# GpSimd instead of VectorE computes the low part of a unit's last state in a recurrent stage

## The chip, the cores and the metric

The program runs on one core of a Trainium2 chip. TensorE (PE) multiplies matrices and loads its weights on a parallel path (PEld), VectorE (DVE) and ScalarE (ACT) work element by element, GpSimd (POOL) does the same with programmable cores, and SyncE (SP) issues DMAs. The engines run on their own and wait for one another through semaphores. The metric is the device time of one execution in microseconds (us).

## The reference

Eight graphs of 2048 nodes with 128 features pass through four layers; each layer normalises `x`, applies a graph network and adds the result to `x`. The change lies in the third layer only. After two products with the adjacency matrix, it runs LSTMs over short windows of nodes:

```python
for p in range(1, MAX_SKIP + 1):          # 1 to 4
    nw = Tv // p
    wins = h[:, :nw * p, :].reshape(Bv * nw, p, Hd)
    last = _lstm_last(Wih[p - 1], Whh[p - 1], bih[p - 1], bhh[p - 1], wins)
    idx = jnp.arange(nw) * p + (p - 1)
    h = h.at[:, idx, :].set(last.reshape(Bv, nw, Hd))
```

A window of `p` nodes takes `p` LSTM steps. The last hidden state overwrites the node at the window's end, and the next `p` reads it.

## The kernel before

The stages run one after the other: preparation, a product, attention, two products, `recurrences`, a product, a perceptron. Here only `recurrences` matters.

It takes the eight graphs in four pairs (pair 0 to 3); within a pair the two graphs are batch 0 and batch 1 (`k` in the code). Nodes lie along the free dimension (2048 columns), so that one LSTM step over many windows is one **unit** of up to 512 columns. There are 18 units: 0 to 3 are the windows of one node, 4 to 7 those of two, 8 to 13 those of three (340 or 344 columns), 14 to 17 those of four. A unit that is the last step of its windows writes the new state into `hx`; these are units 0, 1, 2, 3, 5, 7, 10, 13 and 17. The others hand their state `st` to the next unit.

Every matmul operand is split into a rounded part `hi` and a rest `lo`, and a product is three matmuls (hi with hi, lo with hi, hi with lo). So each unit and batch does this:

- PE: the x part (L1747, L1752), which reads `raw` in units 0 to 3 and `hx` after that, and the h part (L1761), which reads `st`. The wait ahead of the x part names, through `unit.source`, the unit whose low part must be there.
- ACT: sigmoid or tanh of the gates (L1620), and tanh of the cell (L1629).
- DVE: the cell (L1667, or L1672 to L1676), then `hi` (L1691), the full state (L1692) and `lo` (L1696), the last behind waits for the first two.

The order on each engine is written out by hand, unit by unit, batch 0 and batch 1 in turn; in units whose x part is ready early (0 to 4, 6, 8, 11 and 14) DVE does the output of one batch behind the first cell instruction of the other. Between the units of pair i, DVE measures the results of pair i-1 (L139, during units 0 to 7), GpSimd takes the power for their layer norm (L163, L165), and ACT normalises them (L175).

GpSimd has one more task: the low part of the next pair's input, `raw_lo`, one instruction of 2048 columns for each batch (L1595). ACT makes the high part (L1640) behind unit 9 for batch 0 and behind unit 16 for batch 1, and GpSimd, which is idle then, starts at once. SP reloads `raw` behind it. PE transposes the result at the end of a pair (L1776).

Of the kernel before, what the change touches and what calls it, by code (L numbers as in the profile page):

```python
# [4 lines left out]
F32 = mybir.dt.float32  # L5
# [80 lines left out]
class Program:  # L86
# [18 lines left out]
    def sems(self, name, n=2):  # L105
        return [self.sem(f"{name}{k}") for k in range(n)]
# [1292 lines left out]
def lstm_units():  # L1399

    block = lambda s: RESIDUE_AT[s] * 512
    units = [Unit(1, 0, 512, [block(s)], 512, 512, -1) for s in range(SKIP)]
    for first in (0, 2):
        for q in range(2):
            units.append(Unit(2, q, 512, [block(first + q)], 512, 512, first + q))
    piece = lambda m: block(m % SKIP) + THIRD_AT[m // SKIP]
    for g, length, kept, sources in ((2, 170, 170, (5, 7, 7)), (0, 172, 171, (7, 5, 5))):
        for q in range(3):
            units.append(Unit(3, q, 2 * length, [piece(3 * g + q), piece(3 * g + 3 + q)], length, kept,
                              sources[q]))  # L1410
    for q in range(SKIP):
        units.append(Unit(4, q, 512, [block(q)], 512, 512, (10, 13, 13, 10)[q]))
    return units


def runs_of(tile, starts, length):

    if len(starts) == 1:
        return tile[:, starts[0]:starts[0] + length]
    first = tile[:, starts[0]:starts[0] + 1]  # L1420
    return bass.AP(first.tensor, first.offset, [list(first.ap[0]), [starts[1] - starts[0], 2], [1, length]])
# [9 lines left out]
def recurrences(prog, io, keep, weights):  # L1431
# [10 lines left out]
    with ExitStack() as ctx:  # L1442
# [26 lines left out]
        h_in, raw_high, raw_split = sems("h_in"), sems("raw_high"), sems("raw_split")  # L1469
        summed, activated = sems("summed"), sems("activated")  # L1470
        own, cell_ready, squashed = sems("own"), sems("cell_ready"), sems("squashed")
        state, high, low = sems("state"), sems("high"), sems("low")
        x_in, x_out = sems("x_in"), sems("x_out")
        turned, x_done, h_done, h_out, last_out = (sem(s) for s in (
            "turned", "x_done", "h_done", "h_out", "last_out"))
# [39 lines left out]
        NRAW = sum(u.p == 1 for u in units)  # L1515
        SPLIT = {NRAW + 5: 0, NRAW + 12: 1}
        NL = NU - 1

        PARTS = [(t, t + 4) for t in range(0, T, 4)]
        MEASURE = {n: (n // 4, PARTS[n % 4]) for n in range(8)}  # L1520
# [65 lines left out]
        @block.gpsimd  # L1586
        def _(pool):
            ln.pool_setup(pool)

            def split_next(i):  # L1590

                for k in pair:
                    pool.wait_ge(summed[k], i * NG + before[NRAW])
                    pool.wait_ge(raw_high[k], i + 2)
                    pool.tensor_tensor(raw_lo[k][:, :], raw[k][:, :], raw_hi[k][:, :].bitcast(F32),  # L1595
                                       ALU.subtract).then_inc(raw_split[k], 1)

            split_next(0)
            for b in range(2):
                ln.pool(pool, b, h_done, b > 0)  # L1600
            split_next(1)
            with pool.Fori(2, NPAIR - 1) as i:
                for k in pair:
                    ln.pool(pool, i * 2 - 2 + k, h_done, True)
                split_next(i)
            for b in range(B - 4, B):
                ln.pool(pool, b, h_done, True)

        @block.scalar
        def _(act):  # L1610
# [48 lines left out]
        def _(dve):  # L1659
# [18 lines left out]
            def output(i, n, k):  # L1678
                unit = units[n]
                o, c = gate[k][:, 3, 0:unit.size], tc[k][:, 0:unit.size]  # L1680
                if unit.last:
                    o, c = halves_of(o, unit, unit.kept), halves_of(c, unit, unit.kept)
                    h, hi, lo = (runs_of(t[k], unit.runs, unit.kept) for t in (hx, hx_hi, hx_lo))
                else:
                    h, hi, lo = (t[k][:, 0:unit.size] for t in (st, st_hi, st_lo))
                if n == 0 and later(i):
                    dve.wait_ge(summed[k], i * NG)
                dve.wait_ge(activated[k], i * NG + before[n + 1])
                dve.wait_ge(squashed[k], i * NU + n + 1)
                if n < NL:  # L1690
                    dve.tensor_tensor(hi, o, c, ALU.mult).then_inc(high[k], 1)  # L1691
                dve.tensor_tensor(h, o, c, ALU.mult).then_inc(state[k], 1)  # L1692
                if n < NL:
                    dve.wait_ge(high[k], i * NL + n + 1)
                    dve.wait_ge(state[k], i * NU + n + 1)
                    dve.tensor_tensor(lo, h, hi.bitcast(F32), ALU.subtract).then_inc(low[k], 1)  # L1696
# [30 lines left out]
        def _(pe):  # L1727
            def gates_of(i, n, k):
                unit = units[n]
                p, q, size = unit.p, unit.q, unit.size  # L1730
                if n == 0:
                    pe.wait_ge(raw_split[k], i + 1)
                elif p > 1:
                    pe.wait_ge(low[k], i * NL + unit.source + 1)
                x_hi, x_lo = (raw_hi, raw_lo) if p == 1 else (hx_hi, hx_lo)
                x_parts = [(w_hi, x_hi), (w_hi, x_lo), (w_lo, x_hi)]
                h_parts = [(w_hi, st_hi), (w_hi, st_lo), (w_lo, st_hi)]
                if n == 0:
                    if later(i):
                        pe.wait_ge(x_done, i * 2 - 1 + k)  # L1740
                else:
                    pe.wait_ge(activated[k], i * NG + before[n])
                for g in gates[n]:
                    for m, (w, h) in enumerate(x_parts):
                        wg = w[:, 0, p - 1, g * D:(g + 1) * D]
                        if unit.rising:
                            last = pe.matmul(halves_of(ps[k][:, g, 0:size], unit, unit.length), wg,  # L1747
                                             runs_of(h[k], unit.runs, unit.length), start=(m == 0),
                                             stop=(q == 0 and m == 2))
                            continue  # L1750
                        for r, at in enumerate(unit.runs):
                            last = pe.matmul(ps[k][:, g, r * unit.length:(r + 1) * unit.length], wg,  # L1752
                                             h[k][:, at:at + unit.length], start=(m == 0 and r == 0),
                                             stop=(q == 0 and m == 2), skip_group_check=True)
                    if q == 0:
                        last.then_inc(summed[k], 1)
                if q:
                    pe.wait_ge(low[k], i * NL + n)
                    for g in gates[n]:
                        for m, (w, h) in enumerate(h_parts):  # L1760
                            last = pe.matmul(ps[k][:, g, 0:size], w[:, 1, p - 1, g * D:(g + 1) * D],  # L1761
                                             h[k][:, 0:size], start=False, stop=(m == 2),
                                             skip_group_check=not unit.rising)
                        last.then_inc(summed[k], 1)
# [224 lines left out]
```

## Time and profile before

| | us |
|---|---|
| three runs | 3371.41, 3378.92, 3380.02 (median 3378.92) |
| the profiled execution, its own time | 3374.21 |
| its span in the trace | 3372.0 |
| of this, the four pairs of the recurrent stage | about 2174 to 2773 |

The span begins with the first instruction and ends with the last; 2.2 us of the execution lie around it. Clock shares in the trace (PEclk) are shares of TensorE's full speed: 1.00 is 2.4 GHz, 0.50 is 1.2 GHz. A wait in brackets behind a row is the idle time of that engine just before the instruction, and who ended it.

### The profile page before, as it was taken

What the parts mean: (1) busy time and instruction counts of PE and PEld (TensorE: products, weight loads), DVE (VectorE), ACT (ScalarE), POOL (GpSimd) and SP (SyncE); (2) the same over time, 40 slices, a digit from 0 to 9 for tenths busy, and PEclk for the clock granted to TensorE, in tenths of its full rate; (3) what the DMA queues carried; (4) which work ended last, traced back from release to release, by engine and by line L of the source; (5) the groups of instructions that cost most, each with busy time, mean ns of one, the idle gap of its engine ahead of it and who ended that gap; (6) DMA issues with size and microseconds to landing.
All of it is one profiled execution on the core that took longest, in us unless ns stands there. A gap on an engine that the chain in (4) does not pass through costs nothing. (4 is left out here: it accounts for less than half of the span.)

```text
span 3372.0 us, 39977 instructions
## 1 busy us (share of the span) xinstructions
PE 2826.8 (84%) x14962; PEld 2369.5 (70%) x14962; DVE 1708.4 (51%) x2868; ACT 1273.6 (38%) x2136; POOL 222.4 (7%) x121
## 2 busy tenths in 40 slices
PE   1328999859899994999979999698989885999977
PEld 1216888759899993788867878576768674777743
DVE  3874454456767663222232222388787874333336
ACT  3763222245555553111121111266767664111115
POOL 0220111100000100000000000001000000000000
PEclk8558999979999996999989999899999997999979
DMA  7875333231322224111132111301121025223238
GB/s 293 291 264 201 131 122 139 89 132 39 109 67 63 76 56 157 70 57 63 68 144 82 56 63 67 119 13 38 26 75 50 26 63 189 93 94 118 100 129 315
DMA packets 237887, 366.34 MB, mean 109 GB/s; under 512 B 8752, under 2 KB 190272, under 8 KB 216896
## 3 DMA queue, kind: packets, MB, share of 16 engines
q1 hardware_dynamic: 235456, 360.51, 31.2%
q10 hardware_dynamic: 2304, 4.20, 0.3%
q8 instruction: 73, 1.20, 0.2%
q14 instruction: 54, 0.44, 0.0%
HBM read 226.12 MB, written 138.55 MB: 108 GB/s over the span
## 5 line engine op out<-in xcount | busy, mean ns | idle before, releaser
L1040 PE MATMUL n_acc<-n_hb,n_p 128*128 128x129 f32 x4096 | 484.5, 281 | 47.5 <-DVE n_u L998 30.9
L1040 PEld LDWEIGHTS n_acc<-n_hb,n_p 128*128 128x128 f32 x4096 | 478.4, 197 | 49.0 <-issue 28.5
L679 PE MATMUL l_acc<-l_g_hi,l_a_hi 128*128 128x512 f32 x1024 | 336.1, 410 | 86.7 <-DVE l_g_lo L587 80.7
L1620 ACT ACTIVATE r_gate<-r_ps,r_bias 128x512 f32<-128x512 f32 (+2 forms) x504 | 296.7, 638 | 108.4 <-PE r_ps L1761 76.8
L982 DVE SCALAR_TENSOR_TENSOR n_p<-n_e,n_cols,c_mT 128x2048 f32<-128x2048 f32 x128 | 296.0, 2346 | 81.9 <-ACT n_e L952 59.8
L679 PE MATMUL l_acc<-l_g_lo,l_a_hi 128*128 128x512 f32 x1024 | 318.7, 393 | 0.0
L679 PE MATMUL l_acc<-l_g_hi,l_a_lo 128*128 128x512 f32 x1024 | 317.6, 391 | 0.0
L679 PEld LDWEIGHTS l_acc<-l_g_hi,l_a_hi 128*128 128x128 f32 x1024 | 189.4, 190 | 140.4 <-issue 90.8
L952 ACT ACTIVATE n_e<-n_row,n_cols 128x2048 f32<-128x2048 f32 x128 | 260.1, 2083 | 26.8 <-DVE n_p L982 15.3
L534 ACT ACTIVATE l_a_hi<-l_a_raw 128x2048 fp32r<-128x2048 f32 x32 | 61.3, 1917 | 495.2 <-DMA l_a_raw<-adjT 327.1
L679 PEld LDWEIGHTS l_acc<-l_g_hi,l_a_lo 128*128 128x128 f32 x1024 | 193.8, 189 | 41.7
L679 PEld LDWEIGHTS l_acc<-l_g_lo,l_a_hi 128*128 128x128 f32 x1024 | 193.8, 189 | 41.8
L679 PE MATMUL l2a_acc<-l2a_g_hi,l2a_a_hi 128*128 128x512 f32 x512 | 163.5, 401 | 49.4 <-DVE l2a_g_lo L585 45.6
L398 PE MATMUL p_pt<-k_ident,stage 128*128 128x128 f32 x256 | 60.9, 418 | 161.4 <-ACT at L310 115.7
L679 PE MATMUL l2b_acc<-l2b_g_hi,l2b_a_hi 128*128 128x512 f32 x512 | 167.2, 408 | 22.2 <-DMA l2b_rsrow<-rsrow 16.6
L398 PEld LDWEIGHTS p_pt<-k_ident,stage 128*128 128x128 f32 x256 | 49.3, 220 | 172.9 <-ACT at L310 109.8
L679 PE MATMUL l2a_acc<-l2a_g_lo,l2a_a_hi 128*128 128x512 f32 x512 | 159.2, 392 | 0.0
L679 PE MATMUL l2a_acc<-l2a_g_hi,l2a_a_lo 128*128 128x512 f32 x512 | 159.1, 392 | 0.0
L679 PE MATMUL l2b_acc<-l2b_g_lo,l2b_a_hi 128*128 128x512 f32 x512 | 158.6, 391 | 0.0
L679 PE MATMUL l2b_acc<-l2b_g_hi,l2b_a_lo 128*128 128x512 f32 x512 | 158.2, 390 | 0.0
L1747 PE MATMUL r_ps<-r_hx_hi,r_w_hi 128*128 128x512 f32 (+2 forms) x376 | 141.8, 377 | 18.1 <-ACT r_gate L1620 14.0
L577 DVE TENSOR_TENSOR l_a_lo<-l_a_raw,l_a_hi 128x2048 fp32r<-128x2048 f32 x32 | 73.2, 2289 | 147.4 <-ACT l_a_hi L534 147.4
(239 smaller groups left out, 4831.3 us busy)
## 6 DMA issues: line engine op xcount, KB each, us to landing
l_ht<-h SPq DMA_DIRECT2D x48, 512.0 KB, 6.8
a_sb<-in_adj_dram SPq DMA_DIRECT2D x16, 1024.0 KB, 21.7
adjT<-at SPq DMA_DIRECT2D x16, 1024.0 KB, 4.3
anorm<-an SPq DMA_DIRECT2D x16, 1024.0 KB, 3.9
l_a_raw<-anorm SPq DMA_DIRECT2D x16, 1024.0 KB, 6.3
l2a_a_raw<-adjT SPq DMA_DIRECT2D x16, 1024.0 KB, 5.2
l2b_a_raw<-adjT SPq DMA_DIRECT2D x16, 1024.0 KB, 5.8
l_a_raw<-adjT SPq DMA_DIRECT2D x16, 1024.0 KB, 6.5
```

The source lines that it names most:

```text
L398: last = pe.transpose(pt[:, h, c], stage[:, t.par, h * HALF + c], ident[:, :])
L534: act.activation(a_hi[:, t.par], a_raw[:, :, :], ACT.Copy).then_inc(a_high, 1)
L577: dve.tensor_tensor(a_lo[:, t.par], a_raw[:, :, :], a_hi[:, t.par].bitcast(F32), ALU.subtract).then_inc(a_low, 1)
L679: last = pe.matmul(acc[:, t.par, c * 512:(c + 1) * 512], lhs[:, t.par, s], rhs[:, s, c * 512:(c + 1) * 512], start=(s == 0 and lhs is a_hi ...
L952: act.activation(e[:, j % DEPTH], row[:, b.par], ACT.Relu, bias=cols[:, b.par, 1, j:j + 1], scale=cols[:, b.par, 2, j:j + 1]).then_inc(rai ...
L982: dve.scalar_tensor_tensor(pr[:, j % DEPTH].rearrange("p (c i) -> p c i", i=P), e[:, j % DEPTH].rearrange("p (c i) -> p c i", i=P), cols[: ...
L1040: last = pe.matmul(acc[:, k, o:o + D + 1], pr[:, j % DEPTH, t * P:(t + 1) * P], hb[:, b.par, j], start=(j == 0 and o == 0), stop=(j == T - 1),
L1620: act.activation(gate[k][:, g, 0:size], ps[k][:, g, 0:size], ACT.Tanh if g == 2 else ACT.Sigmoid, bias=bias[:, 2, units[n].p - 1, g:g + 1] ...
L1747: last = pe.matmul(halves_of(ps[k][:, g, 0:size], unit, unit.length), wg, runs_of(h[k], unit.runs, unit.length), start=(m == 0), stop=(q = ...
```

## The change

DVE no longer computes `lo` in a unit that is a last step. GpSimd does, for the units in `ends` (0, 1, 2, 3, 5, 7, 10, 13), each behind a wait for `hi` and the full state, and reports through a new semaphore pair, `rest_set`. PE waits for `rest_set` ahead of an x part and for `low`, which now counts only the units that are no last step, ahead of an h part. The source of unit 12 becomes unit 10. GpSimd's whole program in this stage is written out in the order of the units, so that the layer norm stands at units 4 and 9, and the two `raw_lo` at units 14 and 17.

```diff
-    for g, length, kept, sources in ((2, 170, 170, (5, 7, 7)), (0, 172, 171, (7, 5, 5))):
+    for g, length, kept, sources in ((2, 170, 170, (5, 7, 7)), (0, 172, 171, (7, 10, 5))):
...
+        ends = [n for n in range(NL) if units[n].last]
+        NE, NI = len(ends), NL - len(ends)
...
+            def rest_of(i, n, k):
+
+                h, hi, lo = (runs_of(t[k], units[n].runs, units[n].kept) for t in (hx, hx_hi, hx_lo))
+                pool.wait_ge(high[k], i * NL + n + 1)
+                pool.wait_ge(state[k], i * NU + n + 1)
+                pool.tensor_tensor(lo, h, hi.bitcast(F32), ALU.subtract).then_inc(rest_set[k], 1)
+
+            def slot(i, stream, rest):
+                for n in range(NU):
+                    if stream and n in ends:
+                        for k in pair:
+                            rest_of(i, n, k)
+                    if rest and n == 4:
+                        ln.pool(pool, i * 2 - 2, h_done, later(i - 1))
+                    if rest and n == 9:
+                        ln.pool(pool, i * 2 - 1, h_done, True)
+                    for k, at in enumerate((14, 17)):
+                        if n == at and isinstance(i, int) and i < NPAIR - 1:
+                            split_next(i, k)
+                        if n == at and not isinstance(i, int):
+                            with pool.If(i < NPAIR - 1):
+                                split_next(i, k)
+            pairs(pool, slot)
...
-                if n < NL:
+                if not unit.last:
                     dve.wait_ge(high[k], i * NL + n + 1)
                     dve.wait_ge(state[k], i * NU + n + 1)
                     dve.tensor_tensor(lo, h, hi.bitcast(F32), ALU.subtract).then_inc(low[k], 1)
...
-                    pe.wait_ge(low[k], i * NL + unit.source + 1)
+                    pe.wait_ge(rest_set[k], i * NE + ends_until(unit.source + 1))
...
-                    pe.wait_ge(low[k], i * NL + n)
+                    pe.wait_ge(low[k], i * NI + n - ends_until(n))
```

GpSimd's queue at pairs 0 and 1, first before and then now (`r_raw_lo` is the next pair's input, `rln_scale` and `rln_shift` the layer norm, `r_hx_lo` the low part of a last state):

```order
L155 MEMSET rln_half 128x16
L1595 TENSOR_TENSOR r_raw_lo<-r_raw,r_raw_hi 128x2048 x2
L163 TENSOR_TENSOR rln_scale<-rln_var_eps,rln_half 128x16
L165 TENSOR_TENSOR rln_shift<-rln_minus_mean,rln_scale 128x16
L163 TENSOR_TENSOR rln_scale<-rln_var_eps,rln_half 128x16
L165 TENSOR_TENSOR rln_shift<-rln_minus_mean,rln_scale 128x16
L1595 TENSOR_TENSOR r_raw_lo<-r_raw,r_raw_hi 128x2048 x2
```

```order
L155 MEMSET rln_half 128x16
L1608 TENSOR_TENSOR r_hx_lo<-r_hx,r_hx_hi 128x512 x12
L1608 TENSOR_TENSOR r_hx_lo<-r_hx,r_hx_hi 128x2x170 x2
L1608 TENSOR_TENSOR r_hx_lo<-r_hx,r_hx_hi 128x2x171 x2
L1600 TENSOR_TENSOR r_raw_lo<-r_raw,r_raw_hi 128x2048 x2
L1608 TENSOR_TENSOR r_hx_lo<-r_hx,r_hx_hi 128x512 x8
L163 TENSOR_TENSOR rln_scale<-rln_var_eps,rln_half 128x16
L165 TENSOR_TENSOR rln_shift<-rln_minus_mean,rln_scale 128x16
L1608 TENSOR_TENSOR r_hx_lo<-r_hx,r_hx_hi 128x512 x4
```

Sixteen low parts of a pair now stand ahead of the two `raw_lo`, where there was nothing; the first `raw_lo` follows directly on the low parts of unit 13.

DVE at units 13 and 14, before and then now (the first row of each is the cell of unit 14 in batch 0, the next rows the output of unit 13 in batch 1):

```order
L1667 TENSOR_TENSOR r_cell<-r_gate 128x512
L1691 TENSOR_TENSOR r_hx_hi<-r_gate,r_tc 128x2x171
L1692 TENSOR_TENSOR r_hx<-r_gate,r_tc 128x2x171
L1696 TENSOR_TENSOR r_hx_lo<-r_hx,r_hx_hi 128x2x171
L1667 TENSOR_TENSOR r_cell<-r_gate 128x512
L1691 TENSOR_TENSOR r_st_hi<-r_gate,r_tc 128x512
L1692 TENSOR_TENSOR r_st<-r_gate,r_tc 128x512
L1696 TENSOR_TENSOR r_st_lo<-r_st,r_st_hi 128x512
```

```order
L1685 TENSOR_TENSOR r_cell<-r_gate 128x512
L1709 TENSOR_TENSOR r_hx_hi<-r_gate,r_tc 128x2x171
L1710 TENSOR_TENSOR r_hx<-r_gate,r_tc 128x2x171
L1685 TENSOR_TENSOR r_cell<-r_gate 128x512
L1709 TENSOR_TENSOR r_st_hi<-r_gate,r_tc 128x512
L1710 TENSOR_TENSOR r_st<-r_gate,r_tc 128x512
L1714 TENSOR_TENSOR r_st_lo<-r_st,r_st_hi 128x512
```

One DVE instruction is gone between the output of one batch and that of the other; the `lo` of unit 14, which is no last step, stays.

## Rows read from the trace of the kernel before

**Rows 1.** The page's first lines: span, busy time, share, instructions.

```profile
span 3372.0 us, 39977 instructions
...
PE 2826.8 (84%) x14962; PEld 2369.5 (70%) x14962; DVE 1708.4 (51%) x2868; ACT 1273.6 (38%) x2136; POOL 222.4 (7%) x121
```

**Rows 2.** Pairs 2 and 3: window, length, busy time by engine, granted clock, DMA.

```profile
2472.00:2627.00 155.00, 136.14 (x660) 113.81 (x660) 123.59 (x248) 107.45 (x196) 16.17 (x6) 0.96 0.16 41
2627.00:2773.00 146.00, 130.81 (x642) 109.09 (x640) 117.08 (x249) 104.90 (x194) 6.83 (x4) 0.98 0.17 43
```

**Rows 3.** The moved instruction: count, shortest/median/longest duration in ns.

```profile
L1696 DVE TENSOR_TENSOR r_hx_lo<-r_hx,r_hx_hi x64: 511/692/694, 2183.4 to 2735.7; 128x512 fp32r<-128x512 f32 x48, 128x340 fp32r<-128x340 f32 x8, 128x342 fp32r<-128x342 f32 x8
```

**Rows 4.** DVE in time, pair 2, unit 2: start, duration, instruction.

```profile
2490.13 0.68 DVE L1667 TENSOR_TENSOR r_cell<-r_gate 128x512 f32<-128x512 f32 x1
2490.73 0.68 DVE L1691 TENSOR_TENSOR r_hx_hi<-r_gate,r_tc 128x512 fp32r<-128x512 f32 x1
2491.33 0.68 DVE L1692 TENSOR_TENSOR r_hx<-r_gate,r_tc 128x512 f32<-128x512 f32 x1
2492.12 0.69 DVE L1696 TENSOR_TENSOR r_hx_lo<-r_hx,r_hx_hi 128x512 fp32r<-128x512 f32 x1
2492.73 0.86 DVE L139 BATCH_NORM_STATS2 rln_six<-r_xt 128x6 f32<-128x128 f32 x4
2493.51 0.67 DVE L1667 TENSOR_TENSOR r_cell<-r_gate 128x512 f32<-128x512 f32 x1
```

**Rows 5.** All six `raw_lo` (ns), then one in time beside DVE.

```profile
L1595 POOL TENSOR_TENSOR r_raw_lo<-r_raw,r_raw_hi x6: 4606/4662/4719, 2247.9 to 2612.9; 128x2048 fp32r<-128x2048 f32 x6
...
2459.80 4.72 POOL L1595 TENSOR_TENSOR r_raw_lo<-r_raw,r_raw_hi 128x2048 fp32r<-128x2048 f32 x1 [54.65 <-ACT r_raw_hi L1640]
...
2460.84 4.23 DVE L1672 TENSOR_TENSOR r_cell<-r_gate 128x512 f32<-128x512 f32 x1 [0.80 <-ACT r_gate L1620]
```

**Rows 6.** Short GpSimd instructions beside DVE, in time: attention, preparation, recurrences.

```profile
820.46 6.87 DVE L982 SCALAR_TENSOR_TENSOR n_p<-n_e,n_cols,c_mT 128x2048 f32<-128x2048 f32 x3
...
825.64 1.77 POOL L165 TENSOR_TENSOR nln_shift<-nln_minus_mean,nln_scale 128x16 f32<-128x16 f32 x1
...
70.30 2.28 DVE L352 TENSOR_REDUCE small<-an 128x16 f32<-128x2048 f32 x1
...
70.51 0.20 POOL L165 TENSOR_TENSOR pln_shift<-pln_minus_mean,pln_scale 128x8 f32<-128x8 f32 x1
...
2701.41 0.22 POOL L165 TENSOR_TENSOR rln_shift<-rln_minus_mean,rln_scale 128x16 f32<-128x16 f32 x1
```

**Rows 7.** PE in time: matmuls behind a wait, with its length and releaser.

```profile
2206.03 0.50 PE L1761 MATMUL r_ps<-r_st_hi,r_w_hi 128*128 128x512 f32 x1 [2.15 <-DVE r_st_lo L1696]
...
2506.36 0.79 PE L1761 MATMUL r_ps<-r_st_hi,r_w_hi 128*128 128x512 f32 x1 [4.45 <-DVE r_st_lo L1696]
...
2526.60 0.50 PE L1761 MATMUL r_ps<-r_st_hi,r_w_hi 128*128 128x512 f32 x1 [1.17 <-DVE r_st_lo L1696]
...
2543.36 0.43 PE L1761 MATMUL r_ps<-r_st_hi,r_w_hi 128*128 128x340 f32 x1 [1.00 <-DVE r_st_lo L1696]
...
2562.06 0.40 PE L1747 MATMUL r_ps<-r_hx_hi,r_w_hi 128*128 128x344 f32 x1 [3.22 <-ACT r_gate L1620]
...
2588.91 0.50 PE L1761 MATMUL r_ps<-r_st_hi,r_w_hi 128*128 128x512 f32 x1 [0.82 <-DVE r_st_lo L1696]
...
2697.78 0.42 PE L1761 MATMUL r_ps<-r_st_hi,r_w_hi 128*128 128x340 f32 x1 [1.00 <-DVE r_st_lo L1696]
...
2738.92 0.50 PE L1761 MATMUL r_ps<-r_st_hi,r_w_hi 128*128 128x512 f32 x1 [0.82 <-DVE r_st_lo L1696]
```

**Rows 8.** Four microseconds each behind the waits of 4.45 and 3.22 (columns of rows 2).

```profile
2508.00:2512.00 4.00, 4.00 (x11) 3.11 (x10) 2.46 (x7) 2.18 (x4) 0.00 (x0) 0.50 0.00 0
2564.00:2568.00 4.00, 3.83 (x16) 3.84 (x17) 3.79 (x9) 2.28 (x6) 0.00 (x0) 0.62 0.00 0
```

More of the change, by code:

```diff
@@ L1471, in recurrences @@
         own, cell_ready, squashed = sems("own"), sems("cell_ready"), sems("squashed")
-        state, high, low = sems("state"), sems("high"), sems("low")
+        state, high, low, rest_set = sems("state"), sems("high"), sems("low"), sems("rest_set")
         x_in, x_out = sems("x_in"), sems("x_out")
@@ L1517, in recurrences, with ends_until @@
         NL = NU - 1
+        ends = [n for n in range(NL) if units[n].last]
+        NE, NI = len(ends), NL - len(ends)
+        def ends_until(n):
+            return sum(m < n for m in ends)
         PARTS = [(t, t + 4) for t in range(0, T, 4)]
@@ L1588, in _, with split_next @@
             ln.pool_setup(pool)
[L1590 to L1607, printed above, removed]
+            def split_next(i, k):
+                pool.wait_ge(summed[k], i * NG + before[NRAW])
+                pool.wait_ge(raw_high[k], i + 2)
+                pool.tensor_tensor(raw_lo[k][:, :], raw[k][:, :], raw_hi[k][:, :].bitcast(F32),
+                                   ALU.subtract).then_inc(raw_split[k], 1)
+            def rest_of(i, n, k):
[19 more added lines that the diff above has]
+            pairs(pool, slot)
         @block.scalar
```

## The prediction

> **What bounds the kernel now.** I read the page first, then the stretches, then the waits of PE and what stood in front of them. PE is busy for 84% of the span and GpSimd for 7% [rows 1], so work seems to go from a fuller engine to an empty one. But the change touches only the recurrent stage, and there a pair takes 146 to 155 us, of which PE is busy 131 to 136 and DVE 117 to 124 [rows 2]. What ends the stage is PE's matmuls plus PE's waits; DVE counts only where PE waits for it. The waits on the list are the ones that matter: 2.15 (pair 0) or 4.45 us (pair 2) at unit 5, for the low part of unit 4; 1.17 at unit 7 and 1.00 at unit 9, for that of units 6 and 8; 3.22 around unit 11; 0.82 at unit 15 [rows 7]. Pairs 1 and 3 have the same waits as pair 2 within some tenths, but pair 3 lacks the 3.22.
>
> Two of these have a cause that one must see. **Units 0 to 3 are DVE's**: it runs without a gap, 2.60 us from cell to stats for a unit and batch (0.60 cell, 0.60 hi, 0.79 state, 0.60 lo) [rows 4]. Whatever DVE loses there lengthens the wait at unit 5. **The 3.22 is GpSimd's**: while it makes `raw_lo`, a DVE instruction that otherwise takes 0.69 takes 4.23, and ends 0.55 us after GpSimd (2465.07 against 2464.52) [rows 5]. All six `raw_lo` show this, at 4.61 to 4.72 us each. So GpSimd and a DVE instruction with two inputs in SBUF exclude each other. Who is second waits, and comes in at the next end of an instruction: a GpSimd shift that takes 0.22 alone took 1.77 behind a row of three DVE instructions, from 825.64 to 827.41, and the third of these ended at 827.33 [rows 6]. A DVE reduction with one input did not hold it: 0.20 [rows 6].
>
> **The change part by part.** *The work itself.* 64 DVE instructions of 0.69 (48 of them) or 0.51 us (16) go [rows 3], which is 41 us of DVE's time. The same work on GpSimd has no row; its bounds are a 16-column instruction (0.22) [rows 6] and the 2048-column one (4.66) [rows 5]. A line through both gives 0.22 + 496 x (4.66 - 0.22) / 2032 = 1.30 us for 512 columns and 0.93 for 342. I take the line, since the operation and types are those of `raw_lo`. How long it keeps DVE out: in rows 5 the blocked instruction ended 0.55 after GpSimd and needs 0.69, so it was let in 0.14 before GpSimd's end; the hold is about 1.15 us, or 0.8 for the short ones.
>
> *Units 0 to 3.* Behind the state DVE starts its next instruction at once; GpSimd, woken by the semaphore some 0.1 us after the state's end, comes in behind that one. A unit then costs 3 x 0.60 + 1.15 = 2.95 against 2.60: +0.35. Where the four stats follow, GpSimd runs beside them, because they have one input, and the next cell starts 0.80 + 1.15 = 1.95 us behind the state instead of 2.18 (2491.33 to 2493.51) [rows 4]: -0.23, and about -0.7 for the batch whose stats end in the aggregation, which hides GpSimd wholly. Pair 0 has no stats: 7 x 0.35 = **+2.45** (the first of the eight meets an idle DVE). Pairs 1 to 3: 4 x 0.35 - 3 x 0.23 - 0.7 = **0.0** each.
>
> *Hand-overs.* At 5 to 6, 7 to 8, 10 to 11 and 13 to 14 the last state of batch 1 is followed by the cell of batch 1 and the output PE waits for. There the `lo` cost 0.79 (unit 13 less), and GpSimd's hold comes in its stead: +0.5 at 6 (the cell isn't ready, GpSimd goes first and delays it), +0.4 at 8, +0.4 at 11, +0.35 at 14. With unit 14 only in pair 3: 4 x 1.3 + 0.35 = **+5.5**. At 5, 7, 10 and 13 of batch 0 DVE waits for ACT anyhow or the delay meets slack: 0.
>
> *The `raw_lo` of batch 0 moves* from unit 10 to directly behind the low parts of unit 13, in pairs 0 to 2. What it costs now is the difference between pair 2, which has it, and pair 3, which does not: from the wait at unit 9 to that at unit 15, 2588.91 - 2543.36 = 45.55 against 2738.92 - 2697.78 = 41.14: 4.4 us [rows 7]. That is more than the wait of 3.22, because behind it the granted clock is 0.62 for 4 us [rows 8], which loses 1.5. At its new place PE already waits for the low part of unit 14 (0.82) [rows 7]. GpSimd gets in ahead of that unit's output, and the output moves by 0.3 (unit 13's low part) + 4.5 (4.66 less 0.14) = 4.8 us. PE would wait 5.6 us. Behind 4.45 the clock stood at 0.50, TensorE's lower level, for 4 us [rows 8]: 2.0 us lost. So 3 x (4.8 + 2.0 - 4.4) = **+7.2**. The bounds of this term are far apart: if GpSimd came in only behind that output, the next thing late would be batch 1's, and the cost about 0.8 without a change of clock, 3 x (0.8 - 4.4) = -10.8. I take the first, because rows 6 show GpSimd coming in at the next end.
>
> *The clock in pair 0.* The wait at unit 5 grows from 2.15 to 4.6 us, a length behind which the clock fell in pair 2: **+2.0**.
>
> *New waits.* Behind GpSimd's waits stand the layer norm and `raw_lo`. The layer norm at unit 4 starts when unit 3's low parts are done, about 3 us later than now, and ACT uses it behind unit 5: 0. PE's x parts read a low part no earlier than two units after it was made, and both batches' matmuls lie between; unit 12's new source, 10, keeps that distance: 0, and 0.5 each if the cover were gone. SP's reload of `raw` for batch 0 comes a few units later, but is wanted a pair later, 150 us: 0.
>
> Sum: 2.45 + 0 + 5.5 + 7.2 + 2.0 = 17 us. On the profiled execution (3374.21, of which 2.2 lie outside the span) this gives 3391; that execution is 4.7 below the median of the runs. The four known times have their middle at 3376.6, and I take that: **3393 us**.
>
> A rule of the Trainium skill speaks against this change as well (SBUF — State Buffer, section "Who interferes with whom"): of a GpSimd instruction and a DVE one with two SBUF inputs, the one that issues first keeps the shared ports for its whole length, and the other blocks fully. Our rows agree but for the 0.14 us [rows 5]. By the rule the hold would be 1.30, in about 35 places, and the sum 5 us more, 3398.
>
> **The rivals.** *Side by side (ends faster).* If instructions as short as 1.3 us slipped in between DVE's, DVE would only gain: at unit 5 PE's 4.45 goes with its 2.0 of clock, in pair 0 the 2.15, and 0.8 + 0.8 + 0.6 at 7, 9 and 12 in each pair: 3 x 6.45 + 2.15 + 4 x 2.2 = 30.3 less; `raw_lo` still costs its 7.2: -23, 3353. For it speaks only that no row shows such a pair at this length; against it all six `raw_lo`. It decides from a hold below 0.79, what `lo` costs DVE now. *`raw_lo` behind the output (no change).* The -10.8 in place of +7.2, all else as forecast: -1, 3376. For it: GpSimd's issue may be slow enough that DVE passes twice. *Stats block too (slower still).* If the stats kept GpSimd out, the four units with stats in pairs 1 to 3 would cost +0.36 instead of -0.23, and the aggregation more: about +3 a pair, 26 in all, 3403. The reduction in rows 6 is against it, but it met a tiny instruction. *It doesn't do what it says.* The order shows the low parts on GpSimd; 0.02.
>
> **How the numbers follow.** Forecast 0.53, side by side 0.12, behind the output 0.18, stats 0.15, nothing 0.02. About 0.3% (10 us) is what a measurement of this kernel can tell from no change. The forecast's own spread, mostly the clock and the 0.35, is some 10 us: a sixth of it falls within 0.3%. Slower: 0.44 + 0.15 = 0.59; same: 0.09 + 0.17 + 0.02 = 0.28; faster 0.13. The range leaves out most of the fastest rival and the far end of the slowest: 3364 to 3409; the forecast's own is 3383 to 3403.
>
> **What would show it.** In the trace after: 64 GpSimd instructions of 1.2 to 1.4 (512 columns) and 0.9 us; DVE instructions of units 0 to 3 that meet one lasting 1.2 to 1.8 instead of 0.69; PE's wait at unit 5 in pair 0 of 4 to 5 us, in pairs 1 to 3 about as now; no wait of 3 us around unit 11; a wait of 5 to 6 us at unit 15 in pairs 0 to 2, and the clock at 0.50 behind it. I am wrong if DVE's durations stay at 0.69 beside GpSimd, if the wait at unit 15 stays below 2, or if PE waits for GpSimd's low parts themselves.

## The result and the profile after

The kernel after takes 3391.52 us (median of five runs, 3387.23 to 3396.68) against 3375.27 for the kernel before on the same chip (3371.41 to 3380.02): a ratio of 1.0048, with a 95% interval of 1.0033 to 1.0063. That is 16 us slower; 3393 was forecast from a base of 3376.6.

The first lines of the page (span, then busy time, share and instructions of each engine), which answer to [rows 1], and the stretches of pairs 2 and 3, which answer to [rows 2]:

```profile
span 3389.4 us, 39987 instructions
...
PE 2829.2 (83%) x14962; PEld 2370.7 (70%) x14962; DVE 1710.8 (50%) x2804; ACT 1274.6 (38%) x2136; POOL 309.7 (9%) x185
```

```profile
2479.00:2639.00 160.00, 138.92 (x659) 116.34 (x658) 126.20 (x233) 107.59 (x196) 38.44 (x22) 0.93 0.15 40
2639.00:2786.00 147.00, 131.68 (x643) 110.04 (x641) 114.20 (x232) 105.16 (x194) 28.31 (x20) 0.97 0.16 43
```

DVE has 64 instructions fewer and is busy 2.4 us longer: the time in which it is kept out of an instruction counts as busy, and it took the place of the 41 us of work that left. GpSimd, with 64 instructions more, is busy 87 us longer. The span is 17.4 us longer. The recurrent stage, from its first matmul to the first transpose of pair 3, takes 611.97 us (593.68 before), 18.3 more; ahead of it and behind it, where nothing was changed, the two executions differ by -5.1 and +4.2.

The moved instruction, which answers to [rows 3] (count, shortest, median and longest duration in ns), and DVE and GpSimd in time in pair 2, units 1 and 2, which answer to [rows 4]:

```profile
L1608 POOL TENSOR_TENSOR r_hx_lo<-r_hx,r_hx_hi x64: 923/1294/1721, 2178.4 to 2748.6; 128x512 fp32r<-128x512 f32 x48, 128x340 fp32r<-128x340 f32 x8, 128x342 fp32r<-128x342 f32 x8
```

```profile
2493.20 0.68 DVE L1710 TENSOR_TENSOR r_hx<-r_gate,r_tc 128x512 f32<-128x512 f32 x1
2493.81 0.86 DVE L139 BATCH_NORM_STATS2 rln_six<-r_xt 128x6 f32<-128x128 f32 x4
2493.96 1.29 POOL L1608 TENSOR_TENSOR r_hx_lo<-r_hx,r_hx_hi 128x512 fp32r<-128x512 f32 x1 [1.83 <-DVE r_hx L1710]
2494.59 1.21 DVE L1685 TENSOR_TENSOR r_cell<-r_gate 128x512 f32<-128x512 f32 x1
2495.72 0.68 DVE L1709 TENSOR_TENSOR r_hx_hi<-r_gate,r_tc 128x512 fp32r<-128x512 f32 x1
2496.33 0.68 DVE L1710 TENSOR_TENSOR r_hx<-r_gate,r_tc 128x512 f32<-128x512 f32 x1
2496.93 0.68 DVE L1685 TENSOR_TENSOR r_cell<-r_gate 128x512 f32<-128x512 f32 x1
2497.15 1.61 POOL L1608 TENSOR_TENSOR r_hx_lo<-r_hx,r_hx_hi 128x512 fp32r<-128x512 f32 x1 [1.89 <-DVE r_hx L1710]
2497.53 1.77 DVE L1709 TENSOR_TENSOR r_hx_hi<-r_gate,r_tc 128x512 fp32r<-128x512 f32 x1
2499.23 0.68 DVE L1710 TENSOR_TENSOR r_hx<-r_gate,r_tc 128x512 f32<-128x512 f32 x1
```

The reader sees both cases of the prediction. Behind batch 0's state (2493.20) stand four stats, GpSimd runs beside them, and the next cell pays 1.21 instead of 0.69; from that state to the instruction behind the cell it is 2.52 us, where it was 2.78, 2.18 to the cell and its 0.60 [rows 4]. Behind batch 1's state (2496.33) a cell runs, GpSimd comes in at its end, and `hi` takes 1.77; from state to state it is 2.90 us, where 2.60 stood before.

PE's matmuls behind a wait (start, duration, length of the wait and releaser), which answer to [rows 7]: in pair 0 the x parts of unit 3 (batch 1), unit 4 (both batches) and unit 5 (batch 0), then the h part of unit 5; after that the h parts of units 5, 7, 9 and 15 of pair 2 and of units 9 and 15 of pair 3.

```profile
2188.80 0.50 PE L1765 MATMUL r_ps<-r_raw_hi,r_w_hi 128*128 128x512 f32 x1 [0.43 <-ACT r_gate L1638]
...
2191.78 0.47 PE L1765 MATMUL r_ps<-r_hx_hi,r_w_hi 128*128 128x512 f32 x1 [0.62 <-ACT r_gate L1638]
...
2194.68 0.47 PE L1765 MATMUL r_ps<-r_hx_hi,r_w_hi 128*128 128x512 f32 x1 [0.56 <-ACT r_gate L1638]
...
2197.57 0.47 PE L1765 MATMUL r_ps<-r_hx_hi,r_w_hi 128*128 128x512 f32 x1 [0.56 <-ACT r_gate L1638]
...
2203.34 0.62 PE L1779 MATMUL r_ps<-r_st_hi,r_w_hi 128*128 128x512 f32 x1 [2.73 <-DVE r_st_lo L1714]
...
2513.72 0.50 PE L1779 MATMUL r_ps<-r_st_hi,r_w_hi 128*128 128x512 f32 x1 [3.90 <-DVE r_st_lo L1714]
...
2533.36 0.50 PE L1779 MATMUL r_ps<-r_st_hi,r_w_hi 128*128 128x512 f32 x1 [1.76 <-DVE r_st_lo L1714]
...
2550.43 0.65 PE L1779 MATMUL r_ps<-r_st_hi,r_w_hi 128*128 128x340 f32 x1 [0.69 <-DVE r_st_lo L1714]
...
2599.62 0.80 PE L1779 MATMUL r_ps<-r_st_hi,r_w_hi 128*128 128x512 f32 x1 [5.51 <-DVE r_st_lo L1714]
...
2710.22 0.42 PE L1779 MATMUL r_ps<-r_st_hi,r_w_hi 128*128 128x340 f32 x1 [1.30 <-DVE r_st_lo L1714]
...
2752.14 0.50 PE L1779 MATMUL r_ps<-r_st_hi,r_w_hi 128*128 128x512 f32 x1 [1.19 <-DVE r_st_lo L1714]
```

The wait of 3.22 around unit 11 is gone. The wait at unit 15 was 0.82 and is 4.73, 5.51 and 5.51 us in pairs 0 to 2, and 1.19 in pair 3. What stands ahead of it in pair 2, on GpSimd and DVE in time:

```profile
2591.76 0.93 POOL L1608 TENSOR_TENSOR r_hx_lo<-r_hx,r_hx_hi 128x342 fp32r<-128x342 f32 x1 [4.04 <-DVE r_hx L1710]
2592.18 1.05 DVE L1685 TENSOR_TENSOR r_cell<-r_gate 128x512 f32<-128x512 f32 x1 [0.57 <-ACT r_gate L1638]
2592.64 4.98 POOL L1600 TENSOR_TENSOR r_raw_lo<-r_raw,r_raw_hi 128x2048 fp32r<-128x2048 f32 x1
2593.16 5.01 DVE L1709 TENSOR_TENSOR r_st_hi<-r_gate,r_tc 128x512 fp32r<-128x512 f32 x1
2598.09 0.68 DVE L1710 TENSOR_TENSOR r_st<-r_gate,r_tc 128x512 f32<-128x512 f32 x1
```

The `hi` of unit 14's output takes 5.01 us instead of 0.68, and the cell ahead of it 1.05: the output is 4.7 us late, and PE's wait follows it. The clock behind the waits (window, length, busy by engine, granted clock, DMA), which answers to [rows 8]: behind unit 5 of pair 0, behind unit 15 of pair 0, and then at unit 9 of pair 2.

```profile
2203.00:2207.00 4.00, 3.66 (x9) 2.87 (x10) 2.33 (x5) 1.38 (x2) 0.00 (x0) 0.57 0.02 4
2284.00:2288.00 4.00, 4.00 (x11) 3.13 (x10) 1.58 (x3) 2.07 (x3) 0.00 (x0) 0.50 0.27 113
2548.00:2556.00 8.00, 7.32 (x37) 7.09 (x36) 5.61 (x10) 4.56 (x10) 4.61 (x3) 0.57 0.63 161
```

### The profile page after: what moved, and what is told of

Its sections match the earlier page's. It is cut to its first block and busy times, and to the rows that moved or that the text cites. A ratio compares the mean times of both kernels' runs of the same rounds, so it can differ in the third digit from the quotient of the medians.

```text
span 3389.4 us, 39987 instructions
## 1 busy us (share of the span) xinstructions
PE 2829.2 (83%) x14962; PEld 2370.7 (70%) x14962; DVE 1710.8 (50%) x2804; ACT 1274.6 (38%) x2136; POOL 309.7 (9%) x185
## 5 line engine op out<-in xcount | busy, mean ns | idle before, releaser
L1779 PE MATMUL r_ps<-r_st_hi,r_w_hi 128*128 128x512 f32 (+2 forms) x288 | 112.6, 391 | 47.4 <-DVE r_st_lo L1714 47.4
L1765 PE MATMUL r_ps<-r_hx_hi,r_w_hi 128*128 128x512 f32 (+2 forms) x376 | 139.9, 372 | 10.3 <-ACT r_gate L1638 9.9
```

## The experiments

My theory: a GpSimd instruction that reads two operands in SBUF and a DVE instruction with two inputs there exclude each other; the kernel after pays for it by the place at which GpSimd starts, about 10 us for the low parts and 7 for the `raw_lo` that was moved. Rivals: the hand-over through one more semaphore costs the time; or GpSimd's writes do it; or the two parts are not separate.

The lengths of the pairs, from the start of the stage's first matmul to the first transpose of pair 0, and then from first transpose to first transpose (us; one profiled execution each, so small differences may be chance). The last two columns are PE's idle and busy time over the four pairs. The matmuls are the same in all, and the busy time goes mostly with the granted clock: 525.8 at a mean of 0.98 in e4, 540.0 at 0.95 in e2.

| kernel | pair 0 | pair 1 | pair 2 | pair 3 | PE idle | PE busy |
|---|---|---|---|---|---|---|
| before | 137.94 | 153.84 | 152.99 | 148.91 | 61.4 | 532.3 |
| after | 146.65 | 157.14 | 158.23 | 149.95 | 74.1 | 537.9 |
| low parts alone (e1) | 143.47 | 155.83 | 154.02 | 148.43 | 67.1 | 534.6 |
| `raw_lo` late alone (e2) | 141.48 | 157.39 | 156.70 | 152.25 | 67.9 | 540.0 |
| one column (e3) | 136.45 | 146.80 | 146.84 | 138.94 | 43.4 | 525.7 |
| written by memset, one column read (f3) | 136.44 | 146.85 | 146.76 | 138.89 | 43.7 | 525.2 |
| batch 0's low parts alone (f1) | 138.96 | 150.45 | 149.81 | 147.80 | 58.6 | 528.4 |
| batch 1's low parts alone (f2) | 140.52 | 156.77 | 154.18 | 154.31 | 71.6 | 534.1 |
| `raw_lo` in pieces, one batch (e4) | 135.60 | 150.26 | 150.11 | 150.87 | 61.1 | 525.8 |
| `raw_lo` in pieces, both (f4) | 133.65 | 150.27 | 150.12 | 149.87 | 55.2 | 528.8 |
| f1 and f4 together (g1) | 135.34 | 150.13 | 152.29 | 150.20 | 51.1 | 536.9 |

### e1: the low parts alone

The kernel after, with the `raw_lo` of batch 0 back ahead of unit 10's low parts:

```diff
             def slot(i, stream, rest):
                 for n in range(NU):
+                    for k, at in enumerate((10, 17)):
+                        if n == at and isinstance(i, int) and i < NPAIR - 1:
+                            split_next(i, k)
...
-                    for k, at in enumerate((14, 17)):
```

> The changed kernel, but GpSimd makes batch 0's raw_lo ahead of unit 10's low parts, about where it stood before the change, instead of behind unit 13's. My theory (the move of raw_lo costs about 7 us of the 17): PE's wait of 5.5 us at unit 15 falls to about 1.2, a wait of about 3 us returns around unit 11, and the time is about 7 us (4 to 11) below the changed kernel's, 3382 to 3386. The rival, that the low parts alone make the change slower: no difference beyond 2 us from 3391.

Measured: 3383.05 (nine runs) against 3375.93, a ratio of 1.0021 (1.0011 to 1.0031), 7.1 us above the kernel before and 8.5 below the kernel after (3391.52, of another comparison). The two waits change places, as PE's rows around unit 11 and at unit 15 of pair 2 show:

```profile
2565.36 0.39 PE L1765 MATMUL r_ps<-r_hx_hi,r_w_hi 128*128 128x344 f32 x1 [3.15 <-ACT r_gate L1638]
...
2593.05 0.50 PE L1779 MATMUL r_ps<-r_st_hi,r_w_hi 128*128 128x512 f32 x1 [1.18 <-DVE r_st_lo L1714]
```

So both parts cost something, and by about equal amounts.

### e2: `raw_lo` late, nothing else

The kernel before, with one more wait ahead of batch 0's `raw_lo`, for unit 13's state of batch 1:

```diff
                 for k in pair:
                     pool.wait_ge(summed[k], i * NG + before[NRAW])
                     pool.wait_ge(raw_high[k], i + 2)
+                    if k == 0:
+                        pool.wait_ge(state[1], i * NU + 14)
```

> The kernel before, all low parts on VectorE, but GpSimd starts batch 0's raw_lo only when unit 13's state of batch 1 is there: the move of raw_lo alone. My theory: PE waits about 5.5 us at unit 15 in pairs 0 to 2 with the clock at its lower level behind it, nothing at unit 11, and the time is 7 us (4 to 11) above the kernel before, about 3382. The rival (raw_lo costs the same wherever it stands, since it takes DVE out for 4.5 us either way): within 2 us of the kernel before.

Measured: 3389.64 (six runs), a ratio of 1.0041 (1.0027 to 1.0055), 13.7 us above before: more than expected. GpSimd and DVE in pair 2, in time, and then the clock behind the wait of 5.13 that follows and from the end of pair 2 into pair 3 (columns as above):

```profile
2594.36 4.86 POOL L1597 TENSOR_TENSOR r_raw_lo<-r_raw,r_raw_hi 128x2048 fp32r<-128x2048 f32 x1 [34.80 <-DVE r_hx L1694]
2594.76 5.01 DVE L1669 TENSOR_TENSOR r_cell<-r_gate 128x512 f32<-128x512 f32 x1
```

```profile
2602.00:2606.00 4.00, 4.00 (x10) 3.13 (x11) 2.16 (x4) 1.37 (x2) 0.00 (x0) 0.50 0.00 0
2640.00:2652.00 12.00, 10.42 (x36) 8.43 (x37) 7.04 (x6) 4.03 (x7) 0.00 (x0) 0.57 0.56 156
```

The mechanism is the one expected, with a wait of 4.36 to 5.13 at unit 15 and the clock at 0.50 behind it. The rest of the 13.7 has one place that can be named: by the table pairs 0 to 2 lose 3.5 to 3.7 each, and pair 3, which makes no `raw_lo` at all, 3.3 more. There the clock fell behind a wait of 2.06 at pair 2's transposes and was 0.57 over 12 us (5.1 us lost). The kernel before has the same wait of 2.06 there, and its clock was 0.57 over 4 us (2625 to 2629) and 1.00 after that. Why it stayed down longer in e2 no run settles. With e1 this makes 7.1 and 13.7, 20.8 together for the 16.2 of the change; the intervals allow for that, but they don't exclude the rival that the two parts are not separate.

### e3: GpSimd computes one column

The kernel after, with low parts of a single column on GpSimd; DVE sets `hx_lo` to zero once, ahead of the stage, and the other columns stay so, so that the work is not done but all semaphores and waits are there:

```diff
+                for k in pair:
+                    dve.memset(hx_lo[k][:, :].bitcast(F32), 0.0).then_inc(w_split, 1)
...
-                h, hi, lo = (runs_of(t[k], units[n].runs, units[n].kept) for t in (hx, hx_hi, hx_lo))
+                at = units[n].runs[0]
+                h, hi, lo = (t[k][:, at:at + 1] for t in (hx, hx_hi, hx_lo))
```

> The changed kernel with its waits, its order and its semaphores, but each low part on GpSimd is one column instead of 340 to 512 (the other columns of the low parts are zero from the start and stay so: that work is left out). It shows what the change would give if GpSimd's work did not keep VectorE out. My theory (exclusion): VectorE's instructions beside it stay at 0.69 us, the wait at unit 5 falls from 3.9 to below 1 us, and the time is about 30 us below the changed kernel (20 to 40), with raw_lo still at its new place. The rival (the new hand-over between engines and its semaphores cost the time, not the exclusion): no more than 5 us below the changed kernel.

Measured: 3351.36 (four runs), a ratio of 0.9923 (0.9909 to 0.9937): 25 us below before, 40 below after, though `raw_lo` is still at its late place. PE's rows at unit 5 and unit 15 of pair 2:

```profile
2492.13 0.50 PE L1782 MATMUL r_ps<-r_st_hi,r_w_hi 128*128 128x512 f32 x1 [2.22 <-DVE r_st_lo L1717]
...
2570.63 0.80 PE L1782 MATMUL r_ps<-r_st_hi,r_w_hi 128*128 128x512 f32 x1 [5.07 <-DVE r_st_lo L1717]
```

The wait at unit 5 falls from 4.45 [rows 7] to 2.22, that at unit 15 stays. The gain is at the upper edge of what was expected, but the wait at unit 5 is not: it was expected below 1, which only pair 0 shows (0.76), where no stats stand between. So the new semaphore is not what costs; DVE would gain from losing the instruction if nothing held it.

### f3: GpSimd writes nearly all columns and reads one

The one-column kernel again, where GpSimd also sets the other columns of each low part to zero by a memset, which writes but reads nothing (in units 10 and 13 only those of the first of two runs); PE waits for both:

```diff
+                pool.memset(hx_lo[k][:, at + 1:at + units[n].kept].bitcast(F32), 0.0).then_inc(rest_set[k], 1)
...
-                    pe.wait_ge(rest_set[k], i * NE + ends_until(unit.source + 1))
+                    pe.wait_ge(rest_set[k], i * (2 * NE) + 2 * ends_until(unit.source + 1))
```

> The changed kernel, but GpSimd's low part is one column subtracted and then a memset that only writes the other columns (for unit 8 to 13 those of the first run), so the low parts are left out but for one column, and GpSimd's instructions write as much as in the change while they read almost nothing. If it is GpSimd's reads that keep VectorE out, VectorE's instructions stay at 0.69 us beside the memsets and the time is that of the one-column run, 3351 (within 4). The rival (its writes keep VectorE out too): VectorE's instructions beside the memsets take longer and the time lies at least 8 us above the one-column run.

Measured: 3352.27 (four runs), a ratio of 0.9931 (0.9916 to 0.9946), the same as with one column. GpSimd and DVE in time in pair 2:

```profile
2492.96 0.68 DVE L1713 TENSOR_TENSOR r_st_hi<-r_gate,r_tc 128x512 fp32r<-128x512 f32 x1
2493.03 0.52 POOL L1612 MEMSET r_hx_lo<- 128x511 f32 x1
...
2493.56 0.71 DVE L1714 TENSOR_TENSOR r_st<-r_gate,r_tc 128x512 f32<-128x512 f32 x1
```

A two-input DVE instruction beside a GpSimd memset takes its usual 0.68. It is GpSimd's reading that keeps DVE out, not its writing; the rival of the writes falls. The Trainium skill says the same (SBUF — State Buffer, section "Who interferes with whom"): a DVE instruction with two inputs in SBUF contends with a GpSimd instruction that reads there, not with one that only writes. The rows agree, for this one kind of memset.

### f1 and f2: one batch's low parts each

From e1, only batch 0's (f1) or only batch 1's low parts (f2) go to GpSimd; the other batch's stay on DVE:

```diff
-                        for k in pair:
+                        for k in (0,):
...
-                if not unit.last:
+                if n < NL and not (unit.last and k == 0):
...
```

PE's waits for the low parts are set to match, batch by batch.

> As the first experiment (raw_lo back ahead of unit 10), but GpSimd makes the low parts of batch 0 only; VectorE makes those of batch 1 as before the change. My theory: the sign of a moved low part hangs on what follows it on VectorE. Behind batch 0's outputs stand the stats in units 0 to 3 (pairs 1 to 3) or an idle VectorE, so moving them gains 1.4 us in each of three pairs and costs 1 us in pair 0: 3 us below the kernel before (0 to 6), about 3373. The rival (each low part on GpSimd costs the same, 7 us in all for both batches): 3 to 4 us above the kernel before.

> The other half: raw_lo ahead of unit 10, and GpSimd makes the low parts of batch 1 only. My theory: these are followed by the cell and by the output that PE waits for, so all of the loss is here, 1.4 us in units 0 to 3 and 1.3 to 1.6 at the hand-overs of each pair, and the longer wait in pair 0: 9 us above the kernel before (5 to 14), about 3385. The rival (the same cost for each): 3 to 4 us above.

Measured: f1 3370.56 (eleven runs) against 3376.88, a ratio of 0.9981 (0.9970 to 0.9993), 6.3 below before, where 3 (0 to 6) was expected; f2 3386.87 (six runs), 1.0032 (1.0020 to 1.0044), 10.0 above. The same instruction gains in one batch and loses in the other. PE's idle time says so too, 2.8 us less in f1 and 10.3 more in f2; the rest of f1's gain in this execution, 3.9 us, is PE's busy time, which goes with the clock. In f1 (GpSimd, DVE and PE in time, pair 2):

```profile
2491.16 0.86 DVE L139 BATCH_NORM_STATS2 rln_six<-r_xt 128x6 f32<-128x128 f32 x4
2491.32 1.28 POOL L1608 TENSOR_TENSOR r_hx_lo<-r_hx,r_hx_hi 128x512 fp32r<-128x512 f32 x1 [4.43 <-DVE r_hx L1710]
...
2498.81 0.50 PE L1782 MATMUL r_ps<-r_st_hi,r_w_hi 128*128 128x512 f32 x1 [3.66 <-DVE r_st_lo L1714]
```

and in f2:

```profile
2497.73 0.68 DVE L1685 TENSOR_TENSOR r_cell<-r_gate 128x512 f32<-128x512 f32 x1
2497.89 2.88 POOL L1608 TENSOR_TENSOR r_hx_lo<-r_hx,r_hx_hi 128x512 fp32r<-128x512 f32 x1 [4.60 <-DVE r_hx L1710]
2498.33 0.68 DVE L1709 TENSOR_TENSOR r_hx_hi<-r_gate,r_tc 128x512 fp32r<-128x512 f32 x1
2498.93 0.68 DVE L1710 TENSOR_TENSOR r_hx<-r_gate,r_tc 128x512 f32<-128x512 f32 x1
2499.72 1.60 DVE L1714 TENSOR_TENSOR r_hx_lo<-r_hx,r_hx_hi 128x512 fp32r<-128x512 f32 x1
...
2515.23 0.80 PE L1782 MATMUL r_ps<-r_st_hi,r_w_hi 128*128 128x512 f32 x1 [5.23 <-DVE r_st_lo L1714]
```

Behind batch 0's state stand the stats (units 0 to 3 of pairs 1 to 3), which read one input and run beside GpSimd; behind batch 1's stand a cell and batch 0's output, which GpSimd holds up. The wait at unit 5 is 3.66 in f1 and 5.23 in f2, where it was 4.45 [rows 7]. At unit 7 it is 1.18 in f1, as before, and 1.69 in f2: the hand-over costs come from batch 1 alone, as the prediction had it. The sum of the two, +3.7, is less than e1's +7.1, but within the intervals (e1's is 3.7 to 10.5).

### e4 and f4: `raw_lo` in four pieces

The kernel before, with `raw_lo` of batch 0 (e4), or of both batches (f4), made in pieces of 512 columns. Batch 0's pieces wait for the outputs of units 14 and 15; in f4 batch 1's wait for those of 16 and 17, and ACT makes batch 1's high part behind unit 14. From f4:

```diff
-        SPLIT = {NRAW + 5: 0, NRAW + 12: 1}
+        SPLIT = {NRAW + 5: 0, NRAW + 10: 1}
...
-                    pool.tensor_tensor(raw_lo[k][:, :], raw[k][:, :], raw_hi[k][:, :].bitcast(F32),
-                                       ALU.subtract).then_inc(raw_split[k], 1)
+                    for c, own in enumerate((0, 1, 0, 1)):
+                        pool.wait_ge(state[own], i * NU + 15 + k * 2 + c // 2)
+                        s = slice(c * 512, c * 512 + 512)
+                        last = pool.tensor_tensor(raw_lo[k][:, s], raw[k][:, s], raw_hi[k][:, s].bitcast(F32),
+                                                  ALU.subtract)
+                    last.then_inc(raw_split[k], 1)
```

> The kernel before, but batch 0's raw_lo is cut in four pieces of 512 columns, each behind an output of units 14 and 15 (both batches), where PE runs without waits; GpSimd then keeps VectorE out for 1.15 us at a time instead of 4.5. My theory: each piece fits into the slack of the chain there, the 3.2 us wait around unit 11 and the lower clock behind it go in pairs 0 to 2, and the time falls by about 11 us (6 to 13) below the kernel before, to 3362 to 3369. The rival (exclusion costs its length wherever it stands): no gain, within 3 us.

> The kernel before with both raw_lo in four pieces of 512 columns: batch 0's behind the outputs of units 14 and 15, batch 1's behind those of units 16 and 17 (its high part moves on ScalarE from behind unit 16 to behind unit 14). My theory: without batch 1's block of 4.7 us at unit 17, PE's waits at the transposes at a pair's end (2.4 and 2.0 us with batch 0's pieces alone) fall to 1.3 and below 1, in three pairs, so 4 to 9 us below the run with batch 0's pieces, 3361 to 3366. The rival (the pieces fall on the chain of the last unit, which has no slack): the same time as with batch 0's pieces alone, 3369.

Measured: e4 3369.50 (eleven runs), 0.9985 (0.9976 to 0.9993), 6.4 below before; f4 3369.13 (twelve runs), 0.9972 (0.9963 to 0.9981), 7.8 below. e4 is at the edge of its range. f4 missed its range of 3361 to 3366: its time is the one that the rival named, that of e4, and the intervals of the two overlap. A piece and the DVE instruction that it holds up, in e4:

```profile
2588.34 1.29 POOL L1602 TENSOR_TENSOR r_raw_lo<-r_raw,r_raw_hi 128x512 fp32r<-128x512 f32 x1 [4.55 <-DVE r_st L1700]
2588.37 1.82 DVE L1704 TENSOR_TENSOR r_st_lo<-r_st,r_st_hi 128x512 fp32r<-128x512 f32 x1
```

A piece costs DVE 1.13 us, yet PE's waits at units 12 and 15 of pair 2 are 1.01 and 0.82: the 3.2 around unit 11 is gone and little has come in its stead there. What came instead is at the end of the pair (and a wait of 2.94 for 1.08 at the start of pair 3). PE's first transpose in e4, pair 1:

```profile
2463.31 1.97 PE L1784 MATMUL r_ps<-k_ident,r_hx 128*128 128x128 f32 x16 [2.39 <-DVE r_hx L1700]
```

It waited 1.02 before. Over the stage PE is idle as long in e4 as in the kernel before (61.1 and 61.4 us): e4's gain in this execution lies in PE's busy time, 6.5 us less, through the clock. In f4 the first transpose no longer waits (0.25 in pair 0); the first of batch 1, 1.93 to 2.06 in e4, waits 2.75 to 2.81. PE's idle time falls by 5.9 us against e4, so the second batch's pieces do take waits away, as the theory had it, but its busy time grows by 3.0, through the clock. By pair lengths f4 saves 4.3, 3.6 and 2.9 in pairs 0 to 2, where the prediction put 4.4 each on `raw_lo` at its old place, and pair 3 gives 1.0 back.

### g1: both finds together

f1 with f4's pieces: batch 0's low parts alone on GpSimd, and both `raw_lo` in pieces behind units 14 to 17.

> Both finds together, in the order of the kernel after: only batch 0's low parts of units' last steps go to GpSimd (batch 1's stay on VectorE), and both low parts of the raw input are made in four pieces of 512 columns, batch 0's behind the outputs of units 14 and 15, batch 1's behind those of 16 and 17. Theory (GpSimd costs where VectorE has work waiting, and is free where it has none): the two gains come from different waits, the low parts' from the wait at unit 5 (4.5 to 3.7 in pairs 1 to 3) and at units 0 to 3, the pieces' from the 3.2-us wait around unit 11 of pairs 0 to 2, so they add: 6.3 and 7.8 below the kernel before make 10 to 14 below, about 3364. Rival (the two gains are one, a higher granted clock in pairs 0 to 2, which can be had once): no more than 8 below, 3368 or more.

Measured: 3365.29 (six runs, 3359.27 to 3371.97) against 3378.49, a ratio of 0.9960 (0.9946 to 0.9974), 13 us below before and faster than both kernels of this study. The gains add, as the theory had it; the rival (no more than 8) lies outside the interval, whose upper end is 8.8 below. In the trace PE's idle time is 10.3 us less than before, where f1 had 2.8 and f4 6.2 less, while its busy time is 4.6 more: it is the waits that add, and no higher clock. In the profiled execution, which was the slowest of the six, PE waits at units 5 and 12 of pair 2:

```profile
2502.18 0.80 PE L1786 MATMUL r_ps<-r_st_hi,r_w_hi 128*128 128x512 f32 x1 [3.65 <-DVE r_st_lo L1718]
...
2560.63 0.42 PE L1786 MATMUL r_ps<-r_st_hi,r_w_hi 128*128 128x344 f32 x1 [1.01 <-DVE r_st_lo L1718]
```

Unit 5 is as in f1 (3.66) and unit 12 as in f4. At unit 15 of this pair it waits 1.92 (0.82 in pairs 1 and 3).

## Why the prediction was right, point by point

**The sign and the size.** The reason given, that GpSimd holds DVE out for almost as long as it works, is what the experiments show: without its reads the same order of work runs some 40 us faster (e3, f3). The 25 us that these two gain on the kernel before are also the rival "side by side", which had been put at 23. Of the stage's 18.3 us, 12.7 are idle time of PE and 5.6 busy time. The sum had put 13.7 into waits (2.45, 5.5 and 3 x (4.8 - 2.9)) and 3.5 into the clock (2.0 and 3 x 0.5): the waits came out within a microsecond, the clock's loss was put too low.

**By pairs.** From the terms of the sum, pair 0 was to lose 8.15 (2.45, 1.3, 2.4 and 2.0), pairs 1 and 2 3.7 each, and pair 3 1.65. The table of pair lengths gives 8.7, 3.3, 5.2 and 1.0. Pairs 1 and 2 differ by the clock at unit 9. It was 0.57 for 8 us in pair 2 of the kernel after (2548 to 2556) and in the same way in pair 1 of the kernel before, some 3 us lost each at a place where the prediction had none:

```profile
2386.00:2394.00 8.00, 7.59 (x37) 7.37 (x37) 5.52 (x12) 4.68 (x10) 3.42 (x2) 0.57 0.55 137
```

In both it fell behind the wait of 1.4 at the x part of unit 9, and in the other pairs that have the same wait it did not. Which pair it hit is chance as far as these traces show; the two pairs together lost 8.5 for 7.4.

**The duration and the hold.** 1.29 us (forecast 1.30) and 0.92 to 0.93 (0.93). At 2497.15 GpSimd ends at 2498.76 and the blocked `hi` at 2499.30, 0.54 later at 0.68 of own work: let in 0.14 before GpSimd's end, as `raw_lo` had shown [rows 5]. The line between the 16-column and the 2048-column row was good.

**Units 0 to 3.** Pair 0 takes 32.27 us from the stage's first matmul to the one behind the wait at unit 5, and took 29.89: +2.38 for a forecast of 2.45. Pairs 1 to 3, from the first transpose: 0.0, +0.42 and -1.52 for 0.0. In pair 2 this holds 1.7 us of lost clock behind the transposes (0.57 from 2480 to 2484) that the kernel before does not have; in pair 3 the clock is alike, so that the units gave back 1.5 us that the sum did not have.

**The wait at unit 5: wrong.** In pair 0 a wait of 4 to 5 us was forecast; it is 2.73. DVE's lost time did not gather at unit 5: PE met part of it earlier, in four waits for ACT's gates, ahead of the x parts of unit 3 (batch 1), unit 4 (both) and unit 5 (0.43, 0.62, 0.56 and 0.56 us). All five make 4.9 for the 4.6 of the forecast, so the size was right and the place wrong. The step that failed is the sentence that what DVE loses in units 0 to 3 lengthens the wait at unit 5; it overlooked that PE waits for gates, and these for DVE's cells, in between, which pair 2 of the kernel before shows already (0.70 ahead of unit 3 and 0.69 ahead of unit 4). In pairs 1 to 3 the wait even fell, to 3.90 to 3.99. The term of 2.0 for the clock in pair 0 came true by luck: it hung on a wait of 4.6, and the clock fell behind the 2.73 too, 0.57 from 2203 to 2207, 1.7 us lost.

**The hand-overs.** Pair 2 waits 1.76 at unit 7 (1.17 before), +0.6 for a forecast of 0.5; pair 3 waits 1.30 at unit 9, 1.22 at unit 12 and 1.19 at unit 15 (1.00, 0.82 and 0.82), +0.3, +0.4 and +0.4 for 0.4, 0.4 and 0.35. No wait of PE in the stage ends at a low part of GpSimd, as forecast. Low parts as a whole: 10 forecast (2.45, 5.5 and 2.0), 7.1 measured by e1, within its interval.

**`raw_lo`.** This was the term with the widest bounds (+7.2 or -10.8), and the choice of the first was right: GpSimd came in ahead of unit 14's output, which is 4.7 us late for a forecast of 4.8. The wait is 5.51 for a forecast of 5.6 (4.73 in pair 0), and the stretch behind it loses 2.7, 2.6 and 1.5 us in pairs 0 to 2 for a forecast of 2.0 (34.88, 34.64 and 33.47 us from unit 15 to the first transpose, against 32.17, 32.08 and 32.00 in e1). The term was 7.2 and the difference between e1 and the kernel after is 8.5. That e2's move alone costs 13.7 shows the limit of such a sum: 3.3 of it lie in a pair without `raw_lo`, through the clock.

**The rule of the whole length.** 3398 would have come of a hold of 1.30 in all places. The rows show 0.14 less, and the time is 6.5 below, but other terms missed by as much, so the time alone does not decide; the rows do.

**The other rivals.** `raw_lo` behind the output is ruled out by the rows at unit 15. The stats did not block: they take 0.86 for four beside GpSimd, as without it.

## What to carry to other kernels

Work that moves to an idle engine is to be priced by what that engine keeps others from while it works, and that depends on the place: the same 1.29 us on GpSimd gained 6 us behind batch 0's outputs, where DVE had one-input work or none that PE waited for, and lost 10 behind batch 1's, where DVE had two-input work that PE was waiting for. (Of the 6 us part is the clock, as PE's idle time in f1 shows.) Before moving work at all, look for what the idle engine already holds up: cutting both 4.7-us instructions into four and placing the pieces at outputs gained 7.8 us here, where the move lost 16. Where an engine chain is full, lost time shows at the first place where the next engine waits for it, which can be several small waits ahead of the big one.

## What the runs showed of the hardware

- A GpSimd memset of 511 columns (0.52 us) does not slow a two-input DVE instruction beside it (0.68 and 0.71); beside a GpSimd subtraction of 512 columns such an instruction takes 1.77.
- GpSimd does not always come in at the next end of a DVE instruction, as the prediction took it. In f2 the low part that begins at 2497.89 takes 2.88 us: two DVE instructions start and end unhindered, and the third, `lo`, behind a pause of 0.11 us, takes 1.60. Six of f2's 32 low parts take 2.81 to 2.89; none of the kernel after's 64 takes over 1.72. By the rule of the Trainium skill cited in the prediction (SBUF — State Buffer, section "Who interferes with whom"), which instruction comes first would decide (that the first keeps the ports for its whole length the section says of DVE's two-port modes; of instructions with two inputs it says that they contend). Here DVE's later instructions went ahead of a GpSimd one whose record begins earlier. What decides between the two cases was not tried.
- Batch 0's `raw_lo` takes about 4.98 us in the kernel after and 4.61 to 4.62 before: it now begins while a DVE instruction is still running, and its wait counts as busy.
- TensorE's clock fell to its lower level (0.50) in or behind each wait of 4.36 us and more in the stage, in all eleven traces, but also at shorter ones: 2.73 (after, 2203), 2.06 (before, 2625; e2, 2640) and 1.4 (before, 2386; after, 2548). At waits of 1.4 and of 2.06 it stayed up in other pairs and runs. At which of the shorter waits it falls, and so loses 2 to 5 us, no sum by rows could tell here.
